# Sink attention rebuilt on half-height score products, lower channel half first

## The edit

- Keys are kept packed, two heads in a tile's two halves of 64 partitions. A score product takes 64 partitions of both operands: the lower half for one pair, the upper half for the next. The scores of two pairs are made in one go into two of four banks: two mask products, six products of the lower half, then six of the upper half.
- They are issued at odd pairs, after the exponentials of that pair, and ahead of its transposes.
- The sink no longer enters the row maximum; its terms are worked out once for each block of 8 heads pairs, with two exponentials' worth of arguments in one instruction.
- The mixed output is copied raw from one bank (two before); scales come once a block, and GpSimd multiplies the heads by them.
- All transposes and projections of the output, eight and four of them for a batch, move to the next batch's products stage, or behind the last pairs.
- The bias of the values is a product with a row of ones; the low parts of queries and keys are all made on GpSimd; the values are rounded straight from their banks.

```diff
-        k_high = sb("k_high", [P, KVH, SEQ], F16)
+        k_high = sb("k_high", [P, NCH - QCH, SEQ], F16)
...
-        scores = g.bank[0:3]
-        turned = g.bank[3:5]
-        av = g.bank[5:7]
-        misc = g.bank[7]
+        scores = g.bank[0:4]
+        turned = g.bank[4:6]
+        av, misc = g.bank[6], g.bank[7]
...
+        TURNS = {1: (0,), 2: (1,), 3: (2,), 4: (3,), 5: (4,), 6: (5,), 7: (6,), 8: (7,)}
+        PROJECTS = {3: 0, 5: 1, 7: 2, 9: 3}
...
-                        if KEYS_LOW <= k < KEYS_LOW + KCH:
-                            low_keys(b, k - KEYS_LOW)
...
-                        link(dve.tensor_reduce(at, scores[n % 3][:, 0:2 * w].rearrange("p (h k) -> p h k", h=2),
-                                               AX.X, ALU.max, negate=True))
-                        dve.tensor_tensor(at, at, g.neg_sink[:, 4 * k + half:4 * k + 4:2], ALU.min).then_inc(maxed, 1)
-                        if half:
-
-                            dve.wait_ge(maxed, b * NP + n + 1)
-                            dve.tensor_tensor(sinks[:, blk, 4 * k:4 * k + 4], neg[:, blk, 4 * k:4 * k + 4],
-                                              g.neg_sink[:, 4 * k:4 * k + 4], ALU.subtract).then_inc(sink_sum, 1)
+                        dve.tensor_reduce(at, scores[n % 4][:, 0:2 * w].rearrange("p (h k) -> p h k", h=2),
+                                          AX.X, ALU.max, negate=True).then_inc(maxed, 1)
...
-                    def heads_out(m):
+                    def take(m):
...
+                        dve.tensor_copy(raw[:, blk % 2, 4 * k:4 * k + 4, :],
+                                        av[:, 0:4 * VW].rearrange("p (h e) -> p h e", e=VW)).then_inc(taken, 1)
...
+                def scale_heads(b):
+                    for blk in range(BPS):
+                        pool.wait_ge(scaled, b * BPS + blk + 1)
+                        pool.tensor_tensor(y[:, blk, :, :], raw[:, blk % 2, :, 0:DH],
+                                           scale[:, blk % 2, :].unsqueeze(2).broadcast_to([P, HEADS, DH]), ALU.mult).then_inc(y_ready, 1)
...
+                        if tail is not None:
+                            for j in TURNS.get(k, ()):
+                                copy_y(tail, j)
...
-                        bank = scores[n % 3]
                         mask = c.first if blk == 0 else c.band
-                        pe.matmul(bank[:, 0:2 * w], ident_bf, mask, start=True, stop=False)
-                        kv = 2 * (k >= 2) + half
-                        for h in range(2):
-                            for i, (q, kk) in enumerate(((q_low, k_high), (q_high, k_low), (q_high, k_high))):
-                                last = pe.matmul(bank[:, h * w:(h + 1) * w], q[:, 2 * k + h, blk * P:(blk + 1) * P],
-                                                 kk[:, kv, (blk + 1) * P - w:(blk + 1) * P], start=False, stop=h == 1 and i == 2)
+                        banks = scores[2 * m % 4:2 * m % 4 + 2]
+                        for bank in banks:
+                            pe.matmul(bank[:, 0:2 * w], ident_bf, mask, start=True, stop=False)
+                        for half, bank in enumerate(banks):
+                            rows = slice(half * DH, (half + 1) * DH)
+                            for h in range(2):
+                                for i, (q, kk) in enumerate(((q_low, k_high), (q_high, k_low), (q_high, k_high))):
+                                    last = pe.matmul(bank[:, h * w:(h + 1) * w], q[rows, 2 * k + h, blk * P:(blk + 1) * P],
+                                                     kk[rows, k // 2, (blk + 1) * P - w:(blk + 1) * P], start=False, stop=h == 1 and i == 2)
                         last.then_inc(scored, 1)
...
-                    for n in range(3):
-                        score(n)
+                    score(0)
+                    score(1)
                     for n in range(NP + 1):
+                        if n < NP and n % 2 and n // 2 + 2 < NM:
+                            pe.wait_ge(probed, b * NP + n + 1)
+                            score(n // 2 + 2)
                         if n < NP:
                             turn(n)
-                        if n + 3 < NP:
-                            score(n + 3)
...
                         if n >= 1:
                             mix(n - 1)
...
-                for j in (2 * BPS - 2, 2 * BPS - 1):
+                for j in range(2 * BPS):
+                    if j == 0:
+                        pe.wait_ge(taken, NB * NM)
                     turn_y(NB - 1, j)
-                project(NB - 1, BPS - 1)
+                    if j % 2:
+                        project(NB - 1, j // 2)
```

More of the change, by code:

```diff
@@ L368, in sink_attention @@
         neg = sb("neg_max", [P, BPS, HEADS])
-        sinks = sb("sinks", [P, BPS, HEADS])
-        den = sb("den", [P, 2, 4])
-        y = sb("y", [P, 2, HEADS, DH])
+        sink_args = sb("sink_args", [P, 2, 2, HEADS])
+        sink_exps = sb("sink_exps", [P, 2, 2, HEADS])
+        den = sb("den", [P, HEADS])
+        scale = sb("scale", [P, 2, HEADS])
+        raw = sb("raw", [P, 2, HEADS, VW])
+        y = sb("y", [P, BPS, HEADS, DH])
         yT = sb("yT", [P, QCH, P])
-        scores = g.bank[0:3]
-        turned = g.bank[3:5]
-        av = g.bank[5:7]
-        misc = g.bank[7]
+        scores = g.bank[0:4]
+        turned = g.bank[4:6]
+        av, misc = g.bank[6], g.bank[7]
         c = g.c
@@ L393, in sink_attention @@
         p_turned, p_rounded, p_parted = S(tag + "_p_turned"), S(tag + "_p_rounded"), S(tag + "_p_parted")
-        mixed, sink_sum, sinks_exp, y_ready = S(tag + "_mixed"), S(tag + "_sink_sum"), S(tag + "_sinks"), S(tag + "_y")
+        mixed, taken, sinks_set, sinks_exp = S(tag + "_mixed"), S(tag + "_taken"), S(tag + "_sinks_set"), S(tag + "_sinks")
+        scaled, y_ready = S(tag + "_scaled"), S(tag + "_y")
         y_turned, yT_ready, projected, added = S(tag + "_y_turned"), S(tag + "_yT"), S(tag + "_proj"), S(tag + "_added")
-        chain, zeroed = S(tag + "_chain"), S(tag + "_zeroed")
+        chain = S(tag + "_chain")
         centred, u_made = S(tag + "_centred"), S(tag + "_u_made")
[L398 to L405, removed]
+        qk_banks = (scores[0:2], scores[2:4])
+        v_banks = turned
+        NM = NP // 2
+        NEXT_NORM, NEXT_TURN = 1, 4
+        VALUES_MADE, VALUES_LOW = (3, 5), (5, 7)
         VECTOR_SUMS = (0, 1, 7, 9)
-        CHAIN = 64
+        TURNS = {1: (0,), 2: (1,), 3: (2,), 4: (3,), 5: (4,), 6: (5,), 7: (6,), 8: (7,)}
+        PROJECTS = {3: 0, 5: 1, 7: 2, 9: 3}
+        CHAIN = 4 * BPS
         def keys(blk):
@@ L415, in _ @@
             def _(dve):
-                dve.memset(v[:, :, :, DH:VW], 1.0)
+                dve.memset(v_high[:, :, :, DH:VW], 1.0).then_inc(ones, 1)
+                dve.memset(v_low[:, :, :, DH:VW], 0.0).then_inc(ones, 1)
+                dve.memset(one_row[:, :], 1.0).then_inc(ones, 1)
                 def rows_norm(b):
@@ L426, in rows_norm, with add_proj @@
                                       g.stat.rr[:, blks].unsqueeze(2).broadcast_to([P, BPS, D]), ALU.mult).then_inc(normed, 1)
-                def add_proj(b, blk):
-                    if blk == 0:
+                def add_proj(b, first):
+                    if first:
                         dve.wait_ge(u_made, 3)
[L432 to L441, removed]
+                    dve.wait_ge(projected, b * BPS + BPS)
+                    at = g.u[:, bass.DynSlice(b * BPS, BPS), :]
+                    dve.tensor_tensor(at, misc[:, :].rearrange("p (i d) -> p i d", d=D), at, ALU.add).then_inc(added, 1)
                 def rope(b, tail):
@@ L466, in rope @@
                             dve.tensor_tensor(at, at, rope_b[:, k % ROPES, :], ALU.add).then_inc(rope_summed, 1)
[L467 to L477, removed]
+                        if k in VALUES_LOW:
+                            h = VALUES_LOW.index(k)
+                            dve.wait_ge(v_rounded, b * 2 + h + 1)
+                            at = (slice(None), slice(2 * h, 2 * h + 2), slice(None), slice(0, DH))
+                            dve.tensor_tensor(v_low[at], v_banks[h][:, :].rearrange("p (j h e) -> p j h e", j=2, e=DH), v_high[at],
+                                              ALU.subtract).then_inc(v_parted, 1)
+                    if tail is not None:
+                        add_proj(tail, True)
                 def pairs(b, last):
@@ new lines, in sink_terms @@
+                    def sink_terms(blk):
+                        dve.wait_ge(maxed, b * NP + (blk + 1) * PAIRS)
+                        a, z = ROWS["sink"]
+                        i = blk % 2
+                        link(dve.tensor_tensor(den[:, :], neg[:, blk, :], g.row[:, a:z], ALU.add))
+                        dve.tensor_scalar(sink_args[:, i, 0, :], den[:, :], 0.0, None, ALU.min)
+                        dve.tensor_scalar(sink_args[:, i, 1, :], den[:, :], -1.0, 0.0, ALU.mult, ALU.min).then_inc(sinks_set, 1)
@@ new lines, in scales @@
```

(109 more changed lines are left out.)

67 lines of the change are left out of this document (20 added, 47 removed).

## What the kernel has to compute

```python
q = _apply_rope(q, sin, cos); k = _apply_rope(k, sin, cos)
k = jnp.repeat(k, rep, axis=1); v = jnp.repeat(v, rep, axis=1)
logits = jnp.einsum('bhqd,bhkd->bhqk', q, k) / math.sqrt(DH)
mask = (j > i) | (i - j > WINDOW)
logits = jnp.where(mask, -jnp.inf, logits)
lse = jax.nn.logsumexp(logits, axis=-1, keepdims=True)
denom_log = jnp.logaddexp(lse, attn_sink.reshape(1, H, 1, 1))
attn = jnp.exp(logits - denom_log)
y = jnp.einsum('bhqk,bhkd->bhqd', attn, v)
x = x + (y @ proj_w + proj_b)
...
x = x + 0.5 * _L0_ffn_ref(_layernorm(x, axis=-1), ...)
x = x + _L0_attn_ref(_layernorm(x, axis=-1), ...)
x = x + 0.5 * _L0_ffn_ref(_layernorm(x, axis=-1), ...)
```

## Where the time went without the edit

| what | value |
|---|---|
| median of 3 runs (lowest, highest) | 1797.43 us (1797.26, 1799.36) |
| the profiled execution's own time | 1797.55 us |
| span of its trace | 1795.8 us |
| mean granted TensorE clock | 0.863 |
| PE busy | 1265.5 us (70%) |
| DVE busy | 1287.4 us (72%) |
| ACT busy | 840.4 us (47%) |
| POOL busy | 623.0 us (35%) |

### Profiler output for the unedited kernel

The page is one execution under the profiler, slowest core; times in us unless marked ns, Lnnn a source line. Parts: engine busy times, 40 slices in busy tenths (PEclk is TensorE's granted clock), DMA queues, the critical chain, the costliest instruction groups (busy, mean ns, idle before and its releaser), DMA issues. The chain is left out here.

```text
span 1795.8 us, 35794 instructions
## 1 busy us (share of the span) xinstructions
PE 1265.5 (70%) x10707; PEld 939.2 (52%) x10708; DVE 1287.4 (72%) x3488; ACT 840.4 (47%) x2089; POOL 623.0 (35%) x694
## 2 busy tenths in 40 slices
PE   3698989894378707878787865698989893578600
PEld 1485848583166504646464642485858583366400
DVE  4988889995745438878887755989898985655322
ACT  1474747472345305656565531465657472444200
POOL 1503030300177557373734002403030300377475
PEclk9899999995599958989898977899999995599855
DMA  4400000000043701000000000000000000034722
GB/s 115 162 2 2 2 2 2 1 2 24 9 98 98 77 25 26 12 23 12 23 12 12 1 1 1 1 2 2 2 2 2 1 2 24 24 97 101 60 53 65
DMA packets 59911, 53.10 MB, mean 30 GB/s; under 512 B 13426, under 2 KB 51956, under 8 KB 59764
## 3 DMA queue, kind: packets, MB, share of 16 engines
q0 software_dynamic: 10240, 20.99, 7.4%
q1 hardware_dynamic: 47588, 29.16, 5.5%
q10 hardware_dynamic: 1936, 1.07, 0.2%
HBM read 33.36 MB, written 15.73 MB: 27 GB/s over the span
## 5 line engine op out<-in xcount | busy, mean ns | idle before, releaser
L633 ACT ACTIVATE f_probs<-bank,f_neg_max 128x256 f32<-128x256 f32 (+1 forms) x512 | 200.2, 444 | 108.2 <-DVE f_neg_max L496 107.4
L579 POOL TENSOR_TENSOR f_rope_a<-f_rope_a,f_rope_b 128x512 f32<-128x512 f32 x48 | 67.7, 1410 | 468.9 <-DVE f_rope_b L458 468.9
L1108 POOL DMA_INDIRECT f_tile_rows<-rows,f_tile_tokens x192 | 183.6, 956 | 51.6 <-issue 49.6
L771 PE MATMUL bank<-const,f_probs 128*128 128x128 f32 x896 | 150.9, 286 | 34.2 <-ACT f_probs L633 34.0
L507 DVE TENSOR_TENSOR f_p_low<-bank,f_p_high 128x512 f16<-128x512 f32 (+1 forms) x256 | 158.5, 619 | 13.4 <-ACT f_p_high L648 13.2
L494 DVE TENSOR_REDUCE f_neg_max<-bank 128x2 f32<-128x512 f32 (+1 forms) x256 | 157.3, 615 | 6.2 <-issue 6.2
L1192 DVE COPY f_tile_actT<-bank 128x128 f32<-128x128 f32 x192 | 56.0, 291 | 139.1 <-PE bank L1156 137.0
L648 ACT ACTIVATE f_p_high<-bank 128x512 f16<-128x512 f32 (+1 forms) x256 | 139.7, 546 | 23.7 <-PE bank L771 22.4
L790 PE MATMUL bank<-f_v_low,f_p_high 128*128 128x65 f16 x896 | 109.6, 195 | 36.7 <-DVE f_p_low L507 35.9
L1151 PE MATMUL bank<-w_up,f_tile_rowsT 128*128 x384 | 134.7, 435 | 0.0
L757 PE MATMUL bank<-f_k_high,f_q_high 128*128 128x256 f16 (+1 forms) x512 | 134.0, 266 | 0.0
(11 more groups left out here) (298 smaller groups left out, 3753.4 us busy)
## 6 DMA issues: line engine op xcount, KB each, us to landing
expert_rows<-f_tile_y SPq DMA_DIRECT2D x192, 64.0 KB
w_up<-in_L_ffn_W_up SPq DMA_DIRECT2D x2, 2048.0 KB, 11.9
f_tile_rows<-rows,f_tile_tokens POOLq DMA_INDIRECT x192, 2.6
rows<-f_rms_rows SPq DMA_DIRECT2D x8, 256.0 KB, 2.6
l_own_a<-l_dup SPq DMA_DIRECT2D x16, 128.0 KB, 2.4
l_fetched_rows<-expert_rows,l_slots POOLq DMA_INDIRECT x64, 2.5
f_c_rows<-expert_rows,route_slot POOLq DMA_INDIRECT x64, 2.5
out_dram<-x SPq DMA_DIRECT2D x1, 1024.0 KB, 5.1
```

The lines of the kernel that those rows point to most:

```text
L633: last = act.activation(probs[:, n % 2, h, 0:w], scores[n % 3][:, h * w:(h + 1) * w], ACT.Exp, bias=neg[:, blk, col:col + 1])
L771: last = pe.transpose(turned[n % 2][:, at:at + P], probs[:, n % 2, h, j * P:(j + 1) * P], ident)
L1108: pool.indirect_dma_start(out=rows[:, j, :], out_offset=None, in_=g.rows_dram, in_offset=bass.IndirectOffsetOnAxis(ap=idx[:, j:j + 1], axi ...
```

## Expected

VectorE was taken to set the pace before, a serial loop through TensorE after. Pairs with 256 keys +43 and -16, narrow block -24, products stages +18, last batches +24, first batches -24 gave +21 us: 1818 us, range 1762 to 1858.

## Timing with the edit

Change in run time: +4.2%.

The kernel after took 1873.25 us (median of 4 runs, 1866.83 to 1877.12) against 1797.35 us for the kernel before in the same series: a ratio of 1.042, 95% interval 1.039 to 1.045. It is 76 us slower. The profiled executions have spans of 1870.2 and 1795.8 us, so the two traces hold 74.4 us of it.

The account below looks back on a forecast made before the run.

Parts of the forecast that it names:

- The products stage: Three more projections a batch with their transposes enter, low keys leave VectorE: about 3 us more in each of six, +18.
- Pairs with 256 keys: Two pairs take 4.2 us instead of 3.72; 96 steps lose 43 us, about 16 come back where projections no longer interrupt.
- The serial loop: In the pairs, TensorE's scores, transposes, rounding, low part and mixing follow one another before the next scores: 4.2 us for two pairs.
- the sum: Two pairs with 256 keys: scores 1.7, transposes 0.6, rounding 0.60, low part 0.69, mixing 0.4, hand-overs 0.2, together 4.2 us.
- +43 and -16: Pairs with 256 keys: 43 us lost over 96 steps, about 16 us back where projections no longer interrupt.
- I expect nothing of half-height operands issued one half after the other.: Scores of two pairs: no gain from overlap of the halves, so they cost about 1.7 us.
- The strongest way to the other side: Halves overlap or the loop is less serial: two pairs 3.4 us, 31 us gained, 1744 us; chance of faster 0.35.
- The narrow first block: The shorter loop in the narrow first block gives back about 24 us.
- The last batch of each branch: The last batch of each half pays three blocks in the open at about 4 us each, +24 us.
- The first batches: Low values no longer wait behind GpSimd's residual: some 12 us back in the first batch of each half, -24 us.

Follow-up runs that it names:

- the cut projections: The kernel after with seven of the eight products of each projection in the products stage left out: 1855.8 us, ratio 1.034 to the kernel before.

## Afterwards

### Why the prediction was wrong

The forecast was 1818 us, 1762 to 1858, slower; the kernel took 1873 us, 76 us more than before. It got slower because ScalarE's copies of the transposed output stood behind a rounding that they did not need, in the six products stages that carry a batch's transposes and projections: with only those copies moved ahead, the kernel took 1817.3 us, 56 of the 76 us less. The direction of the forecast was right, but not by the loss that it counted on: the pairs with 256 keys were to lose 27 us and gained 22. The main cause was missed.

**The products stage, put at 3 us more in each of six stages.** This is the step that failed: it measured 12.9 us more on average (30.5 to 43.4), 77.6 in all. The prediction counted the projections and transposes that move in, as work, against the low keys that move out. It did not follow who waits for whom. ScalarE copied each transposed piece only behind the rounding of the current chunk, which waits for rotary and sum of a chunk that TensorE had just made, and TensorE needs the copy before its next transposes, projection and chunk. Where no values are made, the ring took 8.15 us for two chunks, in which TensorE waited 1.84 us for the copy. With the copies put ahead of the roundings, the same work took 6.10, and the waits went at two more places of the stage (2.4 us between the third and the fourth chunk, 3.4 behind the last): the six stages took 53 us less. What is left over the stage before, 24 us over six stages or 4 each, is TensorE's added work (it was busy for 31.98 of 33.54 us, before for 23.38 of 29.65): near the 3 us that the prediction had in mind.

**Pairs with 256 keys, put at 4.2 us for two, against 3.72.** The serial loop was there and the steady step grew, but only to 3.97 us: the scores of two pairs took 1.5 us, from the first mask product to the transposes behind them, where the sum had 1.7. The cause is the next point. (The sum itself was off by a little: 4.2 less 3.72 is 0.48, not 0.45.) The stretch with 256 keys got shorter all the same, 43.6 us in place of 46.3. The transposes and projections were gone that had stretched some steps to 4.8 or 4.9 us, and the last step took 2.9 us after 4.3. The forecast was +43 and -16; measured was -22 in all.

**"I expect nothing of half-height operands issued one half after the other."** Wrong. The first product of the upper half started 0.24 us after the first of the lower half, with three of the lower still to start; twelve products took about 0.9 us and not the 1.3 of twelve starts 0.11 us apart. Issued in turn, one of each half, they take 0.66, the step 3.73 us in place of 3.97, and the kernel with only that changed took 1835.3 us, 38 less. So the order held back 38 us that the rebuild could have had. It did not make the kernel slower than before: the pairs are faster than before even so. The strongest way to the other side named in the prediction, 3.4 us a step, was not reached even with mixed halves (3.73).

**The narrow first block, put at 24 us less.** Outside the first batches it hardly moved (73.8 and 73.4 us): the forecast took the loop to be shorter there, but in the batches inside the loop the eight pairs took 12.7 us, as before.

**The last batch of each branch, put at +24 us.** Right in size. What lies behind the last low parts took 24.1 us more. By itself, from the last low part to the last addition, the end of the two branches took 44.8 us after 18.7, 26 more, and the rest 2 less. Four blocks of transposes, copies and projections follow each other in the open. Timeline behind the last pairs of the kernel after, projections of three blocks and the final addition:

```profile
441.52 2.05 PE L689 MATMUL bank<-w_proj,f_yT 128*128 128x128 f32 x16 [0.69 <-ACT f_yT L595]
...
446.04 2.05 PE L689 MATMUL bank<-w_proj,f_yT 128*128 128x128 f32 x16 [0.69 <-ACT f_yT L595]
...
450.56 2.05 PE L689 MATMUL bank<-w_proj,f_yT 128*128 128x128 f32 x16 [0.69 <-ACT f_yT L595]
452.65 0.69 DVE L439 TENSOR_TENSOR u<-bank,u 128x512 f32<-128x512 f32 x1 [19.02 <-PE bank L689]
```

A block takes 4.52 us; VectorE waits 19.02 us for the four.

**The first batches, put at -24 us.** They gave 9.6. The products part lost its wait (28.9 in place of 40.9 us), as forecast, but the row normalisation took the place of the low values behind GpSimd's residual, and the narrow block grew from 12.7 to 19.7 us. Timeline after:

```profile
61.07 3.60 POOL L286 TENSOR_TENSOR u<-x,st_mean 128x2048 f32<-128x2048 f32 x1
...
64.76 3.94 POOL L288 TENSOR_TENSOR u<-u,st_r 128x2048 f32<-128x2048 f32 x1
65.35 3.89 DVE L431 TENSOR_TENSOR f_hn<-f_hn,st_rr 128x512 f32<-128x512 f32 x1
```

The last line is the row normalisation's second operation, which took 0.69 us elsewhere and 3.89 here, and ended 0.54 us behind the GpSimd operation beside it. The Trainium skill, page "SBUF — State Buffer", section "Summary: rules for kernel authors", says that a VectorE operation with two inputs in SBUF and a GpSimd operation that reads SBUF block each other, the second until the first ends; by that rule, the trace agrees. The two held-up operations account for some 4.5 of the 7 us. The clock was low there too. Windows of this block after, in the second batch and in the first:

```profile
172.52:185.19 12.67, 10.26 (x126) 6.96 (x128) 9.60 (x25) 8.44 (x27) 0.00 (x0) 1.00 0.01 1
62.86:82.51 19.65, 13.51 (x124) 9.11 (x126) 14.14 (x26) 8.46 (x27) 10.60 (x3) 0.64 0.08 29
```

In the first the granted clock was 0.64 (0.80 in the same block before) and TensorE was busy 3.25 us longer for the same work. No run separates the two.

One small term was left out: each hand-over from the last pair to the rotary grew by 0.8 us (copy, then four chained small operations for the scales), 5 us in six.

### What to carry to other kernels

When work moves into another stage, draw the order in which each engine meets it, not only its length: an operation that needs nothing of its neighbour still waits for it if it stands behind it in the same program. Look for rings that pass through every engine once; one that costs more than the busiest engine's own work shows as idle time on all of them, and may be cut by moving one line. And before an engine's link in a ring is shortened, check in which steps the ring binds: moving the sums to VectorE shortened one double step of a stage by 0.6 us and left the two where TensorE was full.

### What the runs showed of the hardware

**Products of the two halves of the array overlap even when six of one are issued ahead of six of the other.** In the step with 256 keys, the first start of the second half came 0.24 us behind that of the first half, and both then went on 0.11 us apart. Mixed, twelve products took six intervals. The order of the starts in the trace is not the order of issue: each half issues low query, low key, high parts, twice over, but from the fourth start on the trace has two of each kind in a row: two with the low queries, two with the low keys, two with the high parts. The Trainium skill, page "TensorE: Matmul & The Clock Gate", section "The mechanism", has matmuls in different row groups run at the same time, and the trace agrees. The section also has matmuls start strictly in order. Here they did not, and the measurement decides.

**TensorE starts late behind a turn of the batch loop.** In the kernel after, it was idle for 1.79 to 2.07 us before the first mask product behind each of the four stages that end in a turn, mostly put down to "issue". With the copies moved ahead, where it waits less before the turn, the gap was 0.9 to 1.5 us, and with the cut projections 3.26 to 3.75. The last stage of each branch, which has no turn, shows 0.00 in all three. No experiment isolated it. That it is the jump, and not something else at that place, is argued from the place alone.

**The granted clock** was 0.96 in the stages of the third and fourth batch of the kernel after, and 1.00 in the same two with the copies moved. TensorE, mostly at 2.4 GHz, fell to 1.2 GHz for 3.4 us (10.24 in one stage) in or just behind waits, such as one of 2.80 us for the copy. In four of the six stages that fell on the step from the third to the fourth chunk, which took 5.0 to 5.9 us there and 3.7 in the other two, and in one of them also on the next step, 8.5 us in place of 6.1. That is about 9 us over the six stages, 1.5 of the 12.9. In the other two the clock fell behind the last chunk, on a projection that took 2.96 and 2.99 us, after 2.05 at full clock. With the copies moved, the waits were gone from these stages and so were the falls, but for the last 2 us of one; the two are not told apart in the 53 us.
